# Gate sums placed in the partial products' buffer, attention context of three groups kept in PSUM, weight checks and table fetches moved

### What is the reference?

```python
mod = (_silu(L0_c) @ L0_wmod).reshape(L0_c.shape[0], 6, 1, -1)
sa, ca, ga, sb, cb, gb = (mod[:, 0], mod[:, 1], mod[:, 2], mod[:, 3], mod[:, 4], mod[:, 5])
ga = (2 * (ga >= 0) - 1) * jnp.maximum(jnp.abs(ga), 0.25)
gb = (2 * (gb >= 0) - 1) * jnp.maximum(jnp.abs(gb), 0.25)
h = _layernorm(x, axis=-1) * (1 + ca) + sa
x = x + ga * attention(h)      # Wqkv, softmax over 1024 keys, Wproj, bproj
h = _layernorm(x, axis=-1) * (1 + cb) + sb
x = x + gb * ffn(h)            # gate = silu(...), gate * up, down; integer weights 512 -> 1408 -> 512, minus 128, scaled
return x
```

### What was edited?

- The copies of the two gate sums (`gate_raw`) go to the memory of `partial`, which held the products that the sums were made from, instead of to that of `q_stage`. The wait for the queries' DMAs before these copies is gone; the copies of the products of the last two modulation rows into `partial` now wait for the finished gates.
- GpSimd multiplies the gates before it issues the last keys' third row block, no longer after.
- The scaled context of groups 0 to 2 is written back over its sums in PSUM, and not to the SBUF tile `ctx`; its high and low part are read from there. Whoever reuses the PSUM bank waits for the low part, and the splits wait for both halves.
- The 24 weight pieces are checked in units 8 to 23, one each, and then two, three and three in units 24 to 26. Before, it was one in each unit from 8 to 31.
- ScalarE runs a one-element Exp after the copy of the values' use `("V", 3, 0)`, and a one-element Silu behind the last exponential.

```diff
--- before.py
+++ after.py
@@ -69,7 +69,7 @@
 CLOCK_STEPS = 6
 
 PIECES = 8
-PIECES_IN = {u: 1 for u in range(UNITS - 3 * PIECES, UNITS)}
+PIECES_IN = {u: 1 for u in range(NKT, NKT + 2 * PIECES)} | {3 * NKT: 2, 3 * NKT + 1: 3, 3 * NKT + 2: 3}
 assert sum(PIECES_IN.values()) == 3 * PIECES
 
 
@@ -121,7 +121,8 @@
     own_row, _ = place("own_row", [P, P], FP32)
     cond_in, _ = place("cond_in", [P, KT, B], FP32)
     cond, _ = place("cond", [P, KT, HD], FP32)
-    partial, _ = place("partial", [P, 2, D], FP32)
+    partial, at_partial = place("partial", [P, 2, D], FP32)
+    gate_raw, _ = place("gate_raw", [P, 2, D], FP32, at=at_partial)
     modcol, _ = place("modcol", [P, NMOD, KT, B], FP32)
     sg_col, _ = place("sg_col", [P, HT], FP32)
     su_col, _ = place("su_col", [P, HT], FP32)
@@ -129,6 +130,7 @@
     meanvar, _ = place("meanvar", [P, CT, 2], FP32)
     var_eps, _ = place("var_eps", [P, CT], FP32)
     rstd, _ = place("rstd", [P, CT], FP32)
+    spare, _ = place("spare", [P, 1], FP32)
     minus_half, _ = place("minus_half", [P, CT], FP32)
     half_max, _ = place("half_max", [P, NG, HG, OT, 2], FP32)
     nmax, _ = place("nmax", [P, 2, HG, OT], FP32)
@@ -162,7 +164,6 @@
     w_raw, at_wraw = place("w_raw", [P, 3, KT, KV], FP32)
     stage, _ = place("stage", [P, 2, 2, CH], FP32R, at=at_wraw)
     q_stage, _ = place("q_stage", [P, 2, CH], FP32R, at=at_wraw + 8 * KT * KV)
-    gate_raw, _ = place("gate_raw", [P, 2, D], FP32, at=at_wraw + 8 * KT * KV)
     early_end = mark[0]
     assert early_end <= nc.sbuf_usable_end, (early_end, nc.sbuf_usable_end)
 
@@ -334,6 +335,10 @@
 
     columns_done, columns_ready = sem("columns_done"), sem("columns_ready")
 
+    def ctx_home(g):
+
+        return A[:, g % 2, 0:OWN] if g < NG - 1 else ctx[:, :]
+
     def gate_bank(ht):
 
         return A[:, 0, 0:OWN] if ht == 0 else S[:, ht % 2, 0:OWN]
@@ -559,7 +564,7 @@
             pe.wait_ge(exp_done, u + 1)
             if kt == 0:
 
-                wait(pe, ctx_ready, (g - 1) * OT)
+                wait(pe, ctx_lo_ready, (g - 1) * OT)
             for h in range(HG):
                 at = (hg * HG + h) * HD
                 mm = pe.matmul(A[HD * h:HD * (h + 1), g % 2, 0:OWN], v[:, b * NKT + kt, at:at + HD], probs[:, u % PSLOTS, h, :],
@@ -661,7 +666,7 @@
             pe.matmul(M[:, tt, :], ident[:, :], x1[:, tt, :], start=False, stop=False)
         proj(NG - 1)
 
-        pe.wait_ge(ctx_ready, (NG - 1) * OT)
+        pe.wait_ge(ctx_lo_ready, (NG - 1) * OT)
         pe.wait_ge(exp_done, UNITS)
         for at, n in enumerate((CB, SB)):
             mod_sum(n, A[:, 0, at * KT * B:(at + 1) * KT * B]).then_inc(columns_done, 1)
@@ -780,6 +785,7 @@
             if kind == "P":
 
                 wait(act, use_done, next((USE_AT[u] + 1 for u in USES if u[0] == "S" and u[2] == i - 2), 0))
+                wait(act, gates_ready, 1 if i in (CB, SB) else 0)
                 nc.scalar.activation(partial[:, i % 2, :], bank, ACT.Copy).then_inc(bank_free[n % 2], 1)
             elif kind in "KQ":
                 if kind == "K" and ch > 0:
@@ -793,7 +799,6 @@
                 at = ch * CT + 2 * i
                 nc.scalar.activation(v[:, at:at + 2, :], bank.rearrange("p (t n) -> p t n", t=2), ACT.Copy).then_inc(bank_free[n % 2], 1)
             else:
-                wait_queries(act, 1)
                 nc.scalar.activation(gate_raw[:, i - GA, :], bank, ACT.Copy).then_inc(bank_free[n % 2], 1)
 
         def copy_m(g):
@@ -804,10 +809,10 @@
         def high_ctx(g):
             for half in range(OT):
                 at = slice(half * P, (half + 1) * P)
-                act.wait_ge(ctx_ready, g * OT + half + 1)
+                act.wait_ge(ctx_ready, g * OT + half + 1 if g == NG - 1 else (g + 1) * OT)
 
                 wait(act, proj_ready, (g - 1) * OT)
-                nc.scalar.activation(ctx_hi[:, g % 2, at], ctx[:, at], ACT.Copy).then_inc(ctx_hi_ready, 1)
+                nc.scalar.activation(ctx_hi[:, g % 2, at], ctx_home(g)[:, at], ACT.Copy).then_inc(ctx_hi_ready, 1)
 
         for use in uses_of(0)[:4]:
             evacuate(USE_AT[use])
@@ -825,6 +830,8 @@
                         split_x(ch + 1, range(2, KT))
                 if use == FIRST_TURN:
                     copy_m(0)
+                if use == ("V", 3, 0):
+                    nc.scalar.activation(spare[:, :], ones[:, 0:1], ACT.Exp)
 
                 behind = USES[USE_AT[use] - 1]
                 if behind[0] == "Q":
@@ -853,6 +860,7 @@
                 copy_m(g + 1)
             if kt == 5 and g >= 1:
                 high_ctx(g - 1)
+        nc.scalar.activation(spare[:, :], ones[:, 0:1], ACT.Silu)
         high_ctx(NG - 1)
         act.wait_ge(columns_ready, 2)
         for part, ready in ((xs[:, 0, :, :], x2_hi), (x2full, x2_full)):
@@ -962,12 +970,12 @@
 
             wait(dve, ctx_hi_ready, g * OT)
             wait(dve, ctx_lo_ready, g * OT)
-            nc.vector.tensor_tensor(ctx[:, at], A[:, g % 2, at], rden[:, at], ALU.mult).then_inc(ctx_ready, 1)
+            nc.vector.tensor_tensor(ctx_home(g)[:, at], A[:, g % 2, at], rden[:, at], ALU.mult).then_inc(ctx_ready, 1)
 
         def low_ctx(g, half):
             at = slice(half * P, (half + 1) * P)
-            dve.wait_ge(ctx_hi_ready, g * OT + half + 1)
-            nc.vector.tensor_tensor(ctx_lo[:, g % 2, at], ctx[:, at], ctx_hi[:, g % 2, at].bitcast(FP32), ALU.subtract).then_inc(ctx_lo_ready, 1)
+            dve.wait_ge(ctx_hi_ready, g * OT + half + 1 if g == NG - 1 else (g + 1) * OT)
+            nc.vector.tensor_tensor(ctx_lo[:, g % 2, at], ctx_home(g)[:, at], ctx_hi[:, g % 2, at].bitcast(FP32), ALU.subtract).then_inc(ctx_lo_ready, 1)
 
 
         gate_rows, gate_in = (t[:, :, :].rearrange("p g n -> p (g n)") for t in (gates, gate_raw))
@@ -1156,10 +1164,9 @@
                 restack_queries(pool, ch // (NCH // B), range(1, 2), q_copied)
             if ch >= VECTOR_SPLIT:
                 low_x(ch)
-        restack_keys(pool, NCH - 1, range(2, 3), k_copied)
-
         pool.wait_ge(gates_sized, 1)
         nc.gpsimd.tensor_tensor(gates[:, :, :], gates[:, :, :], gate_raw[:, :, :], ALU.mult).then_inc(gates_ready, 1)
+        restack_keys(pool, NCH - 1, range(2, 3), k_copied)
         pool.wait_ge(wp_loaded, 16)
         pool.wait_ge(gates_ready, 1)
         nc.gpsimd.tensor_tensor(wp_raw[:, :, :], wp_raw[:, :, :], gates[:, 0:1, :].broadcast_to([P, NG, D]), ALU.mult).then_inc(wp_gated, 1)
```

### Where does the old version spend its time?

How to read it: one execution, slowest core, us unless ns; L and a number is a source line. 1 busy time by engine, 2 the same in 40 slices (tenths; PEclk the granted TensorE clock), 3 DMA queues, 4 the chain that set the end, 5 groups by cost and what they waited for, 6 DMA issues and landing times.

```text
span 221.1 us, 4554 instructions; the slowest of 8 cores (211.7 to 221.1 us)
## 1 busy us (share of the span) xinstructions
PE 198.1 (90%) x1476; PEld 150.6 (68%) x1476; DVE 138.8 (63%) x256; ACT 90.1 (41%) x132; POOL 105.2 (48%) x93
## 2 busy tenths in 40 slices
PE   6988799989999992899989999998999979999970
PEld 6966479867779971586754655655665668999950
DVE  5533978769784872167876199999488773111141
ACT  2015525326715711122197658766464145222220
POOL 7620558406903470008999949387454141322220
PEclk9999999999999997599999999999999999999998
DMA  5999958968783983006469980593000000000002
GB/s 121 301 314 330 339 213 193 242 186 182 176 308 68 236 157 163 0 3 164 121 190 294 338 314 14 148 353 122 3 0 3 2 1 0 3 0 0 3 4 98
DMA packets 8521, 31.54 MB, mean 143 GB/s; under 512 B 1968, under 2 KB 2992, under 8 KB 6704
## 3 DMA queue, kind: packets, MB, share of 16 engines
q1 hardware_dynamic: 6512, 28.06, 41.3%
q0 software_dynamic: 1056, 2.62, 5.4%
q10 hardware_dynamic: 928, 0.54, 1.1%
HBM read 22.82 MB, written 0.52 MB: 106 GB/s over the span
## 4 chain that ended last, share of the span: by engine, by line
PE 51%; DMA 14%; POOL 9%; DVE 9%; issue 7%; SPq 4%; ACT 2%; ACTq 1%; DVEq 0%; POOLq 0%
PE S L691 9%; DMA w_raw<-wq 8%; PE S L552 7%; PE A L565 5%; PE M L701 5%; PE A L448 4%; PE M L528 4%; DMA q_stack<-q_stage 3%; PE A L581 3%; POOL k_stack L1138 3%; DMA k_stack<-stage 3%; SPq L277 2%; PE A L459 2%; POOL psum L1177 2%; POOL wp_raw L1165 2%
## 5 line engine op out<-in xcount | busy, mean ns | idle before, releaser
L926 DVE TENSOR_REDUCE half_max<-M 128x1 f32<-128x512 f32 x64 | 42.9, 688 | 22.5 <-PE M L528 21.4
L845 ACT ACTIVATE probs<-S 128x1024 f32<-128x1024 f32 x32 | 32.4, 1023 | 15.0 <-PE S L552 8.1
L1177 POOL TENSOR_TENSOR psum<-probs 128x1024 f32<-128x1024 f32 x12 | 28.9, 2414 | 14.6 <-ACT probs L845 14.3
L528 PE MATMUL M<-k_stack,q_stack 96*128 96x512 f32 x64 | 27.6, 433 | 1.3 <-DVE half_max L926 1.3
L277 POOL DMA_DIRECT2D k_stack<-stage x16 | 8.9, 563 | 35.4 <-DVE stage L920 35.4
L552 PEld LDWEIGHTS S<-q_stack,k_stack 97*128 97x128 f32 x128 | 17.8, 189 | 10.4 <-issue 9.9
L552 PE MATMUL S<-q_stack,k_stack 97*128 97x256 f32 x128 | 22.6, 299 | 1.2 <-ACT q_stack L801 0.6
L691 PEld LDWEIGHTS S<-xs,ffn_w_r 128*128 128x128 f32 x160 | 20.3, 190 | 0.8
L691 PE MATMUL S<-xs,ffn_w_r 128*128 128x256 f32 x160 | 20.7, 282 | 0.0
L995 DVE TENSOR_SCALAR_CACHE_REDUCE ffn_w_r<-ffn_int 128x704 fp32r<-128x704 uint32 x24 | 20.2, 877 | 0.0
L565 PE MATMUL A<-probs,v 128*32 128x256 f32 x256 | 19.8, 389 | 0.0
(11 more groups left out here) (120 smaller groups left out, 392.2 us busy)
## 6 DMA issues: line engine op xcount, KB each, us to landing
wmod_sb<-wmod SPq DMA_DIRECT2D x6, 1024.0 KB, 10.4
xin<-x SPq DMA_DIRECT2D x4, 1024.0 KB, 9.8
k_stack<-stage SPq DMA_DIRECT2D x32, 128.0 KB, 3.9
ffn_int<-wg SPq DMA_DIRECT2D x1, 2816.0 KB, 13.8
ffn_int<-wu SPq DMA_DIRECT2D x1, 2816.0 KB, 21.4
ffn_int<-wd SPq DMA_DIRECT2D x1, 2816.0 KB, 12.4
k_stack<-stage POOLq DMA_DIRECT2D x16, 128.0 KB, 3.7
wp_raw<-wproj SPq DMA_DIRECT2D x1, 1024.0 KB, 7.4
```

Source lines behind the costliest of these rows:

```text
L528: pe.matmul(M[:, n % 2, :], q_stack[b][0:STACK, hg, h, qt * P:(qt + 1) * P], k_stack[b][0:STACK, hg, h, half * BANK:(half + 1) * BANK], st ...
L845: nc.scalar.activation(probs[:, u % PSLOTS, :, :].rearrange("p h t -> p (h t)"), S[:, u % 2 * 2:u % 2 * 2 + 2, :].rearrange("p h t -> p (h ...
L926: nc.vector.tensor_reduce(half_max[:, g, h, qt, half:half + 1], M[:, n % 2, :], AX.X, ALU.max).then_inc(max_done, 1)
L1177: nc.gpsimd.tensor_tensor(psum2[:, j % 2, :, :], probs[:, 2 * j % PSLOTS, :, :], probs[:, (2 * j + 1) % PSLOTS, :, :], ALU.add).then_inc(p ...
```

### What were the times without the change?

| what | value |
| --- | --- |
| median of 3 runs (range) | 223.37 us (223.0 to 225.35) |
| profiled execution, its own time | 222.67 us |
| its span, slowest core (core 2) | 221.1 us |
| spans of the eight cores | 211.7 to 221.1 us |
| busy on that core: PE, DVE, POOL, ACT | 198.1 us (90%), 138.8 (63%), 105.2 (48%), 90.1 (41%) |
| chain that ended last, by engine | PE 51%, DMA 14%, POOL 9%, DVE 9%, issue 7%, SPq 4%, ACT 2% |

### Faster or slower?

New time over old: 0.9645, so faster.

The changed kernel takes 215.44 us (median of four runs, 215.33 to 215.91) against 223.32 us for the kernel before: 0.9645 of its time, 95% interval 0.9605 to 0.9685. Ratios here leave out executions in which one die as a whole ran over 1% longer than the other at a lower clock, or that took over 1.5% more than the fastest of the same kernel, as one of 234.42 us in the fifth experiment, where two cores of a die ran at a mean clock of 0.83. The profiled execution took 215.33 us; its eight cores span 209.9 to 213.8 us, where before it was 211.7 to 221.1.

A forecast was written before the change was run, and what follows sets the result against it. TensorE, held by the gate sums' copy and busy nine tenths or more from there to attention's end, was taken as the bound. Gains 6.8 + 0.8 + 0.4 = 8.0 give 215.4 us; plus 0.4, 215.8 us, range 212.8 to 218.8.

The forecast's parts named there:

- Stall and half clock, 4.1 + 2.7 us: At the last chunk's keys: TensorE's 4.1 us wait for the gate sums' copy and 2.7 us of slow keys go, 6.8 us.
- nearly all of it would reach the end: From the gates to the end of attention TensorE is nine tenths busy, so nearly all of the 6.8 us shortens the kernel.
- a term of 0.8 us: Gates' multiplication, 2.40 us on GpSimd, moves ahead of the keys' DMA issue; earlier first pair sum gains 0.8 us, Exp table included.
- Context in PSUM, counted as nothing: In attention: keeping the context in PSUM was given no gain.
- The checks at the end of attention, put at 0.4 us: Four weight pieces' chain at attention's end, 1.62 us, lies mostly beside TensorE's last denominators; moving it gains 0.4 us.
- The Silu table, counted as nothing: The Silu table's early load was given no gain.
- 0.4 us for another core being last: Other cores stalled less than core 2 and one may now be last, so 0.4 us was added to the forecast.
- The way to the other side: Attention's eight last pieces arrive before their weights, VectorE delays the third group's context, ScalarE stops: 224 us; slower 0.02.

The follow-up runs named there:

- the fifth experiment: The kernel before with the gate sums copied into the partial products' memory and the one-element Exp after the values' copy; 217.14 us, 0.9684 of the time before.

### Why was the prediction right, and where it was not?

The main cause: the change removes a wait at the gate sums, which held TensorE for up to 4.3 us and let its granted clock fall to half; and the early load of the Exp table keeps the clock from falling at the next thin place, the first exponentials. Each half is needed. With the wait gone and the table loaded late (all other parts of the change in) the profiled execution took 222.46 us, four runs 219.68 to 223.99; with the wait there and the table loaded early it was 220.3 us, with both cured 215.44, before 223.32. With these two alone, and no other part of the change, it took 217.14 us, 0.9684 of the time before.

- **Stall and half clock, 4.1 + 2.7 us: right.** On the slowest core before, the stage from the gate sums to the first denominators took 37.4 us, and on a core of the same execution that did not wait 30.7. Wait and slow keys added up to the difference on each of the eight cores to 0.2 us. The slow keys count for 2.5 us there, from their first start to their last end; the prediction's 2.7 was a difference of rows of the chain, which count a first matmul behind running work only from the end of the one ahead. That a standstill, and not the work, brought the clock down: with extra matmuls in place of the wait all eight cores kept the full clock there, where five of eight had fallen. The Trainium skill, page "TensorE: Matmul & The Clock Gate", section "What's actually happening", says that the reduced clock is the default and activity lifts it; the traces here agree, with the keys at 5.46 us behind a wait of 3.8 to 4.3 and 2.77 (3.0 counted from first start to last end) behind work.
- **That nearly all of it would reach the end by itself: wrong.** The prediction took it that TensorE is busy enough behind the gates. With the gate sums' place changed alone, six of eight cores ended at 212.3 to 214.2 us, but core 3 and core 6 at 220.3 and 218.9, with half the clock for 17 us from the first exponentials on, and the kernel took 222.07 us against 223.11. TensorE was shown busy all that time, at 14.00 of 14 us: the busy share hides that the work takes twice as long. The forecast of the whole came out because the change also holds the early load, which the prediction had not counted on for this: in this step it was luck.
- **The Exp table, inside a term of 0.8 us: mis-sized.** The load itself takes 1.28 us on ScalarE. The Trainium skill, page "ScalarE: Activation LUTs", section "What ACT_TABLE_LOAD costs", gives about 1283 ns for it, and the trace agrees. But leaving it where it was costs 222.46 - 215.33 = 7.1 us between the profiled executions, and 3.8 us between the nearest two runs, for it makes a place where the clock falls on some core. On cores that kept the clock the 0.8 was good: the stage takes 30.1 us with GpSimd's new order and no early table, 30.4 with the early table and the old order and 29.5 with both, 0.9 less than with neither.
- **Context in PSUM, counted as nothing: wrong by about 0.8 us.** The unit loop takes 49.6 to 49.7 us on seven of eight cores and took 50.5 before. With context and checks undone it took 50.7 to 50.8 us on all eight, and the kernel 216.01. In the kernel before, a subtraction of two SBUF tiles on VectorE met a sum of GpSimd, and both ended nearly together:

```profile
137.62 2.41 POOL L1177 TENSOR_TENSOR psum<-probs 128x1024 f32<-128x1024 f32 x1
```

```profile
137.50 2.69 DVE L970 TENSOR_TENSOR ctx_lo<-ctx,ctx_hi 128x128 fp32r<-128x128 f32 x2
```

  Two such subtractions take 0.48 us when one input is in PSUM, and 0.49 from SBUF where no sum of GpSimd ran beside them. From here VectorE was busy with hardly a gap up to the next context and came late for it; ScalarE waited 1.5 us for that, and TensorE 0.6 us for ScalarE's copy of the maxima. The changed kernel has no such wait on this core. Before:

```profile
ACT ctx_hi L810 <- DVE ctx L965: 1.5, 1, 1.5
```

```profile
PE S L552 <- ACT q_stack L801: 0.6, 1, 0.6
```

  The Trainium skill, page "SBUF — State Buffer", section "SBUF: two separate sides", says that VectorE with two SBUF inputs and GpSimd lock one pair of ports for a whole instruction; the two ends at 140.0 and 140.2 us fit that. The checks' move was not undone by itself. Up to this wait, in units 8 to 23, both kernels check one piece in each unit, so the wait is put down to the context; this is argued, and no run shows it alone.
- **The checks at the end of attention, put at 0.4 us: smaller, and not shown.** From the last denominators to the last transposition core 2 takes 9.4 us, and took 9.6; but with the gate sums' place changed alone, and the checks as before, six cores take 9.3 to 9.4. The row of 1.62 us from which the prediction took this term holds two pieces, not four: a piece is one conversion and one read of its accumulator, 0.81 us.
- **The Silu table, counted as nothing: nearly so.** It was not tested by itself. On cores with the full clock the stage of the FFN takes 33.8 to 33.9 us before and 33.7 after.
- **0.4 us for another core being last: right in kind.** Core 2 gained 9.0 us and the kernel 7.9, since a core with 50.7 us in the unit loop and 35.1 us in the FFN's stage, where core 2 has 49.6 and 33.7, now ends last.
- **The way to the other side did not come.** It was that the eight last checks, packed into three units, hold VectorE back until TensorE stalls again, at 224 us. They ran without a gap, about 0.81 us each, and were done before the denominators that VectorE's next step needs. No stall came from them. A time near 223 us could have come another way, by the late table.

What stays open: the kernel before loads the table just as late, TensorE is as little busy there (3.23 us in 4 on core 2), and none of its eight profiled cores fell. An earlier arrival does not explain it: core 7 of the kernel before, which hardly stalled, began its first exponentials at 103.8 us, among the times of cores that fell (102.6 and 105.1 us with the gate sums' place changed alone), and kept its clock. So the late load is shown to bring the falls once the wait is gone, and the early load to prevent them; that TensorE's thin work during the load is what lets the clock go is an inference. Which cores fall, and why none did before, no run tells. One execution of each kernel has a trace; of the others the mean clocks are on record. In every run with the wait gone, the table late and no filler some core is at 0.957 or less; in the runs that the ratios use of kernels with the table early, none is under 0.965. In runs of the kernel before without a trace single cores go down to 0.958; whether any of them fell at the first exponentials no trace shows.

### What carries over to other kernels?

When a stall goes, look for the next thin place on TensorE's path, even where nothing is shown waiting for long: a gain of several microseconds can be eaten by a lower clock on a single core of eight. Read the granted clock by stretches on every core, since the busy share looks full at half clock, and judge small preparations (a table load taken early) by the clock they protect, not by their own duration. Cores of one execution that waited for different times are an experiment that is already there: what remains after the supposed costs are taken off must be the same on all of them.

### What was not expected of the hardware?

- A fall of the clock can last: at the first exponentials the half clock stayed for 17 us of unbroken work in the two variants with the wait gone and the table late, 7.2 to 7.4 us lost; behind the stall of 3.8 to 4.3 us it was over with the first key projection, 2.5 us lost.
- Two cores of one execution with the same busy time in that place (3.13 us in 4) fared differently.
- A 128x128 fp32 matmul of the filler took 7.15 / 32 = 0.22 us and shows as two records.
